# Plain compares instead of accumulating ones in the first chunk of a recommendation tower

### What does this kernel compute?

```python
e = jnp.stack([tbl_0[ids[:, 0]], tbl_1[ids[:, 1]], ..., tbl_25[ids[:, 25]]], axis=1)
combined = jnp.concatenate([dense_output[:, None, :], e], axis=1)
interactions = jnp.einsum('bfd,bgd->bfg', combined, combined)
iu, ju = jnp.triu_indices(27, k=1)
z = jnp.concatenate([dense_output, interactions[:, iu, ju]], axis=1)
h = jnp.concatenate([z, dense_output], axis=1)
h = jnp.maximum(h @ W_top1 + b_top1, 0.0)
h = jnp.maximum(h @ W_top2 + b_top2, 0.0)
y = h @ W_top3
```

### What does the change do?

The compares of the first chunk (`c == 0`, 32 of 326 steps) are `tensor_scalar` with `is_equal` alone. They write the same one-hots, without the second operation and without the accumulator output. The other chunks keep the accumulating form.

```diff
                 many = len(UNITS[u])
+                if c == 0:
+                    nc.vector.tensor_scalar(onehot[0:VP, n % OH_BUFS, 0:many, :], ids_b[0:VP, unit % IDS_BUFS, 0:many, :],
+                                            row_no[UNIT_STEPS[u]][0:VP, s:s + 1], None, ALU.is_equal).then_inc(hot_ready, 1)
+                    return
+
                 nc.vector.tensor_scalar(onehot[0:VP, n % OH_BUFS, 0:many, :], ids_b[0:VP, unit % IDS_BUFS, 0:many, :],
                                         row_no[UNIT_STEPS[u]][0:VP, s:s + 1], 0.0, ALU.is_equal, ALU.add,
                                         accum_out=found[0:VP, n % OH_BUFS:n % OH_BUFS + 1]).then_inc(hot_ready, 1)
```

### What did one profiled run look like?

The page is one execution under the profiler, slowest core; times in us unless marked ns, Lnnn a source line. Parts: engine busy times, 40 slices in busy tenths (PEclk is TensorE's granted clock), DMA queues, the critical chain, the costliest instruction groups (busy, mean ns, idle before and its releaser), DMA issues.

```text
span 399.3 us, 10297 instructions
## 1 busy us (share of the span) xinstructions
PE 358.2 (90%) x4130; PEld 324.9 (81%) x4130; DVE 282.0 (71%) x775; ACT 176.8 (44%) x321; POOL 268.7 (67%) x284
## 2 busy tenths in 40 slices
PE   1598796988999899989999899989999899987877
PEld 0587685888989899889989799789998799886865
DVE  3699799989857896489847897489847896563010
ACT  3553354444434543455325543455424553356223
POOL 6777777777777777777777777777777777730000
PEclk9998998999999999999999999999999999999889
DMA  7991354153113521144112431134112431132300
GB/s 197 260 210 49 94 179 104 54 124 109 48 53 93 115 81 53 54 116 119 54 54 91 99 97 51 53 105 126 54 53 90 102 97 54 54 84 65 69 7 0
DMA packets 43447, 35.66 MB, mean 89 GB/s; under 512 B 32820, under 2 KB 35524, under 8 KB 43400
## 3 DMA queue, kind: packets, MB, share of 16 engines
q1 hardware_dynamic: 34408, 16.76, 17.2%
q0 software_dynamic: 8832, 18.11, 15.9%
q10 hardware_dynamic: 160, 0.14, 0.1%
HBM read 29.00 MB, written 5.98 MB: 88 GB/s over the span
## 4 chain that ended last, share of the span: by engine, by line
PE 69%; POOL 18%; issue 6%; ACT 5%; DMA 1%; DVE 0%; ACTq 0%; POOLq 0%
PE ps_hot L530 28%; POOL rows L479 18%; PE ps_gram L550 12%; PE ps_mlp L579 10%; PE ps_mlp L585 6%; PE ps_turn L502 6%; ACT x L610 2%; PE ps_mlp L589 2%; PE ps_ids L515 2%; PE ps_ids L579 1%; ACT hidden L694 1%; PE ps_ids L585 1%; PE ps_turn L579 1%; ACT hidden L696 1%; DMA rows<-in_tbl,idx 1%
## 5 line engine op out<-in xcount | busy, mean ns | idle before, releaser
L479 POOL DMA_INDIRECT rows<-in_tbl,idx x276 | 267.8, 970 | 84.9 <-issue 82.0
L756 DVE TENSOR_SCALAR_CACHE_REDUCE onehot<-ids_b,row_no 125x512 fp32r<-125x512 f32 (+1 forms) x326 | 208.4, 690 | 46.0 <-PE ps_hot L530 41.6
L530 PE MATMUL ps_hot<-onehot,tab_hi 125*128 125x256 f32 x588 | 173.1, 321 | 18.4 <-DVE onehot L756 18.4
L530 PE MATMUL ps_hot<-onehot,tab_lo 125*128 125x256 f32 x588 | 154.0, 287 | 0.0
L530 PEld LDWEIGHTS ps_hot<-onehot,tab_hi 125*128 125x128 f32 x588 | 114.6, 195 | 32.2 <-DVE onehot L756 11.3
L530 PEld LDWEIGHTS ps_hot<-onehot,tab_lo 125*128 125x128 f32 x588 | 115.6, 197 | 0.3
L550 PE MATMUL ps_gram<-x 128*54 128x54 f32 x2048 | 60.6, 215 | 10.7 <-ACT x L610 9.7
L550 PEld LDWEIGHTS ps_gram<-x 128*54 128x54 f32 x2048 | 55.2, 130 | 17.2 <-ACT x L610 10.4
L366 DVE COPY cells<-ps_gram 54x432 f32<-54x432 f32 x64 | 39.1, 610 | 35.1 <-PE ps_gram L550 32.5
L610 ACT ACTIVATE x<-ps_turn 128x512 f32<-128x512 f32 (+1 forms) x68 | 45.5, 674 | 36.4 <-PE ps_turn L502 36.2
L610 ACT ACTIVATE cells<-ps_gram 54x432 f32<-54x432 f32 x64 | 33.6, 525 | 47.2 <-PE ps_gram L550 44.5
(11 more groups left out here) (62 smaller groups left out, 224.5 us busy)
## 6 DMA issues: line engine op xcount, KB each, us to landing
gram_scratch<-cells SPq DMA_DIRECT2D x64, 91.1 KB
rows<-in_tbl,idx POOLq DMA_INDIRECT x276, 3.5
pairs<-gram_scratch SPq DMA_DIRECT2D x96, 26.0 KB
x<-in_tbl SPq DMA_DIRECT2D x3, 448.0 KB
rows<-in_r_dense_output SPq DMA_DIRECT2D x16, 64.0 KB
w<-in_tbl SPq DMA_DIRECT2D x2, 448.0 KB
hidden<-in_W_top SPq DMA_DIRECT2D x3, 234.0 KB
cells<-in_tbl SPq DMA_DIRECT2D x1, 560.0 KB
```

The costliest lines, as they stand in the source:

```text
L479: pool.indirect_dma_start(rows[:, t % 2, row_slot[f], :], None, tables[f - 1], bass.IndirectOffsetOnAxis(ap=idx[:, t, f - 1:f], axis=0)).t ...
L530: last = nc.tensor.matmul(ps_hot[unit % 2][:, j, :], tab[0:VP, s, :], onehot[0:VP, n % OH_BUFS, j, :], start=(s == 0 and part == 0 and j = ...
L756: nc.vector.tensor_scalar(onehot[0:VP, n % OH_BUFS, 0:many, :], ids_b[0:VP, unit % IDS_BUFS, 0:many, :], row_no[UNIT_STEPS[u]][0:VP, s:s + ...
```

### How fast was the old version?

| | before |
|---|---|
| time, median of 3 runs | 400.39 us (400.14 to 401.27) |
| the profiled execution: time, span | 401.14 us, 399.3 us |
| TensorE matmul (PE) busy | 358.2 us, 90% of the span |
| VectorE (DVE) busy | 282.0 us, 71% |
| GpSimd (POOL) busy | 268.7 us, 67% |
| ScalarE (ACT) busy | 176.8 us, 44% |
| chain that ended last, by engine | PE 69%, POOL 18%, issue 6%, ACT 5% |
| gathers (line 479) | 276, 970 ns each, 84.9 us idle ahead of them, 82.0 of it "issue" |
| accumulating compares (line 756) | 326 steps, 208.4 us in all, 690 ns each; their accumulator reads 83 ns each |

### What was predicted before the run?

GpSimd's back-to-back gathers were taken to bound the kernel up to about 98.8 us, TensorE behind that. VectorE's saving counted nothing; the gathers' 2.0 us loss, taken as 1.8 us, gave 402.2 us, range 400.0 to 404.2.

### Faster or slower?

The kernel now needs 0.61% more time.

| | before | after |
|---|---|---|
| time, median | 400.43 us (11 runs) | 403.65 us (11 runs) |
| ratio | | 1.0061, 95% interval 1.0034 to 1.0088 |
| profiled execution: time, span | 401.14 us, 399.3 us | 403.65 us, 401.8 us |
| VectorE busy | 282.0 us | 276.3 us |
| GpSimd busy | 268.7 us | 271.7 us |

The kernel became slower by 0.3% to 0.9%; the ratio is of fast runs alone and leaves out one run after, 407.67 us. The profile page after has the same shares of the chain as before; what grew is the gathers' time.

What follows compares the result with a forecast made beforehand.

Steps and rivals of the forecast that it cites:

- VectorE's saving buys nothing, as TensorE waits for the gathers: Before 40 us: some 10 us leave VectorE, but TensorE only waits longer at the gathers, so no time is gained.
- A delay of the gathers is kept to the end: Behind the second chunk's last gather waits, near 98.8 us, TensorE sets the pace, so a shift there should last.
- Plain compares run at double pace and hold what a gather needs: First chunk: a plain compare of 512 columns takes 0.43 us, against 0.74 accumulating, and blocks gathers as subtracts do.
- 25 gathers, a share of 0.4, some 0.2 us each, 2.0 us in all: First chunk: plain compares fill 12.6 of about 31 us; gathers hitting one wait out its rest, 2.0 us altogether.
- Shifted subtracts, 1 us either way: First chunk: subtracts moved by the faster compares meet gathers at other points, changing the loss by 1 us either way.

### Why was the prediction right, and by which step not?

The main cause of the slower time is that VectorE held two of GpSimd's gathers (indirect reads of table rows) for longer. Where four plain compares in a row ran straight into a pair of subtracts (two-input instructions that make the tables' low parts), two gathers grew to 3.15 and 3.55 us; a free one takes 0.94 us, and at the same two pairs they had taken 1.75 and 1.71 us. From 5 to 42 us the gathers lost 6.2 us to VectorE instead of 3.4 us, and TensorE's wait for them at the end of the second chunk ended 3.1 us later. With the compares next to the subtracts accumulating again and the other 24 plain, no gather took over 1.71 us and the time was 400.21 us, where the kernel before took 400.91 us on the same chip, a ratio of 0.9987 (0.9958 to 1.0015). With only the four ahead of each pair plain, one gather of 3.06 us was back and the ratio was 1.0051 (1.0030 to 1.0073). With only the four behind it plain, no gather took over 1.95 us and the ratio was 1.0008 (0.9974 to 1.0043). The kernel with the four ahead leaves an open end: in its one trace the gathers were not late in sum, so its loss of time was not traced to them.

What makes a gather miss its turn was narrowed down, not settled. Only three gathers in the eight traces took over 2.2 us, and these are the ones that were passed over between two subtracts. All three were at pairs with four plain compares directly ahead, and all began 0.11 us into the last of these compares or into the first subtract. None of the conditions was enough without the others. With the same row and the same pair, a gather that began 0.80 us into the first subtract got in after it. In a row of six plain compares, one that began 0.11 us into a compare got in when that compare ended. Behind an accumulating compare, one that began 0.07 us into the first of two shorter subtracts ended 0.76 us after that first one. A start within 0.11 us at a pair of the long subtracts without the row ahead was not seen; with one plain compare ahead the two starts were 0.13 and 0.14 us in, and both gathers got in after the first.

Point by point:

- *VectorE's saving buys nothing, as TensorE waits for the gathers.* Right in the outcome. TensorE's waits for gathers rose from 1.2 to 4.8 us, and its waits for one-hots fell only from 18.4 to 17.3 us. The saving was overrated: VectorE's busy time fell by 5.7 us, where some 10 had been predicted. The accumulator's read was counted as time of its own, but it overlaps the next compare: accumulating compares of 512 columns start 0.67 us apart, not 0.82, and plain ones 0.40 us.
- *A delay of the gathers is kept to the end.* Right for the part between that wait and the last chunk. With all compares as before and twelve small fills on GpSimd that left the gathers 1.9 us late at that wait, TensorE stood 1.9 to 2.0 us later from there up to 351 us, and the kernel took 401.85 us to the 400.91 us of before, a ratio of 1.0026 (1.0006 to 1.0046). What reached the end was thus 0.2 to 1.8 us. The two profiled spans came out equal, 399.3 us, as the execution before had its half-clock stretch near 372 us and this one had none there.
- *Plain compares run at double pace and hold what a gather needs.* Right. They took 0.48 us for 512 columns (0.43 was estimated). With the 294 of the seven later chunks plain the gathers lost 9.6 us more there, while in the trace before gathers that met accumulating compares alone took 0.94 to 0.95 us.
- *25 gathers, a share of 0.4, some 0.2 us each, 2.0 us in all.* The step that failed: it counted on a short loss at each of many gathers. Most gathers that were hit did go on when the instruction that hit them ended, but far fewer were hit. Three gathers beside plain compares alone lost 0.18, 0.03 and 0.24 us, under 0.5 us in all; at the rate of the later chunks, 0.033 us for each, it would be some 1.0 us for 32. The loss came instead as two long holds, 2.2 and 2.6 us over a free gather, against some 0.8 us each at the same pairs before. That the sum stood near the estimate is chance: 2.8 us in the first chunk against 1.8.
- *Shifted subtracts, 1 us either way.* Here the prediction allowed for gains and losses at subtracts that move. The gathers that met the first subtracts at 7.89 and 11.13 us before lost 0.7 and 0.2 us there; after, they lost nothing. That is 1 us back, inside the 2.8 us. The long holds at the later subtracts are a larger change, and the wrong way.
- *The clock.* It was no term of the sum. Behind the 2.34 us wait TensorE ran at 1.2 instead of 2.4 GHz for 3.4 us, and its distance to the kernel before grew from 3.0 to 4.2 us in the profiled execution. The execution before had a half-clock stretch near its end that was missing after, so the spans differ by only 2.5 us.

The Trainium skill bears on this (SBUF — State Buffer, "Who interferes with whom"): a VectorE instruction in a two-port mode contends with GpSimd, one with two inputs in SBUF (the on-chip memory) contends with a GpSimd instruction that reads SBUF, and the accumulating form of `tensor_scalar` is left out of the two-port modes. The traces agree: before, gathers took 0.94 us beside accumulating compares and 1.18 to 1.81 us where they began 0.2 to 0.9 us into a subtract of the first chunk. By the page the one that issues second blocks until the first is done. The runs show more: a gather may also be passed over at the next change of instruction. How VectorE and GpSimd settle who goes next was not shown; one plain compare ahead of a pair left the gather at 1.89 us, four ahead of it made 3.06 us and more in three of the four pairs that were seen.

### What carries over to other kernels?

Where GpSimd issues gathers back to back and they set a wait, price a VectorE instruction by what it holds, not only by its length: the slower accumulating compare cost the gathers nothing that shows, and the plain one, of two thirds its time, did. Look above all at places where a row of such instructions runs into long two-input ones: there two gathers lost 2.2 and 2.6 us, and with accumulating compares put next to the subtracts no gather there was passed over. VectorE had time to spare here, and making it faster gained nothing.

### What did the runs show of the hardware?

- A hold can outlast the instruction. Between two back-to-back subtracts a waiting gather got through when accumulating compares, or one plain one, stood ahead of the pair. When four plain ones did, it didn't in three cases of four (it ended 0.8 to 0.9 us past the second subtract instead of the first).
- The delay goes both ways: the longest plain compare, which began at 34.49 us beside a gather that ran from 34.01 to 34.95 us, took 719 ns where the median was 478.
- After TensorE had waited 2.34 us for gathers its granted clock fell to 1.2 GHz for 3.4 us, and in that execution the late gather cost it 1.2 us beyond its own delay. With the fills on GpSimd, where it waited 1.55 us at the same place, the clock stayed at 2.4 GHz. With only the eight compares next to the subtracts plain it waited 1.80 us there and the clock fell for 3.4 us as well: the gathers were 0.9 us late, and TensorE stood 2.3 us behind the kernel before up to 351 us.
